# A vision-transformer block on one core: the head rebuilt and the first normalisation shared over three engines

## What was changed

The loads are put in another order: the six input pieces first (the small rows between the third and the fourth), then both halves of the values' weights. TensorE runs eight matmuls on constants before the first input. The position rows are formed by GpSimd, their high and low part stacked in one tensor, so that one matmul adds them. The values' weights are split by GpSimd, ScalarE and DVE together. In the first normalisation DVE computes a scale and a shift and ScalarE applies them; the second stays one DVE operation, behind semaphores of its own. The passes of the values that take the weights' low part come last. ScalarE issues two of the layout transfers of the last tile and does the first two exponentials ahead of the queries of the next pair. The second half of the ternary weights is formed in two pieces, and the first two output sums are put among the last low parts of the hidden layer. Renamed semaphores and buffers are left out below, and so is the changed order of the banks.

```diff
-        onehot, PT = overlay(("onehot", [SEQ, TOKENS], F32R), ("PT", [128, 2, BLOCKS * SEQ], F32))
...
...
+        def laid_out(queue, i, m, key, row, rows_of):
+            at = 64 * (m // 2 % 2) + key
+            queue.wait_ge(v_ready, 2 * i + 2)
+            queue.dma_start(Vc[at:at + rows_of, m // 4 * 2 + m % 2, :],
+                            Vt[row:row + rows_of, i, :]).then_inc(vc_ready, 16)
...
-                if k == KP - 1:
-                    sp.dma_start(pos_sb[:, :], pos).then_inc(ld_small, 16)
+                sp.dma_start(xw_sb[:, k, :], xw[k]).then_inc(ld_xw[k], 16)
+                if k == 2:
+                    sp.dma_start(pos_sb[0:KEYS, :], pos[0:KEYS, :]).then_inc(ld_small, 16)
+                    sp.dma_start(pos_sb[KEYS:SEQ, :], pos[KEYS:SEQ, :]).then_inc(ld_small, 16)
                     sp.dma_start(first_sb[0:1, :], cls).then_inc(ld_small, 16)
                     sp.dma_start(first_sb[1:SEQ, :], tok_bias.broadcast_to([SEQ - 1, DIM])).then_inc(ld_small, 16)
-                    sp.dma_start(wv_sb[:, 0, :], wv[:, 0, :]).then_inc(ld_wv[0], 16)
-                sp.dma_start(xw_sb[:, k, :], xw[k]).then_inc(ld_xw[k], 16)
-            sp.dma_start(wv_sb[:, 1, :], wv[:, 1, :]).then_inc(ld_wv[1], 16)
+            for k in range(KD):
+                sp.dma_start(wv_sb[:, k, :], wv[:, k, :]).then_inc(ld_wv[k], 16)
+            begin = 2 * KD * 256
+            sp.dma_start(wqk_sb[:, 0:begin], wqk[:, 0:begin]).then_inc(ld_wqk01, 16)
...
-                sp.wait_ge(v_ready, 2 * i + 2)
-                for m, key, row, rows_of in value_copies(i):
-                    at = 64 * (m // 2 % 2) + key
-                    sp.dma_start(Vc[at:at + rows_of, m // 4 * 2 + m % 2, :],
-                                 Vt[row:row + rows_of, i, :]).then_inc(vc_ready, 16)
+                for n, copy in enumerate(value_copies(i)):
+                    if i < NT - 1 or n % 2 == 0:
+                        laid_out(sp, i, *copy)
...
             pool.affine_select(out=onehot[:, :], in_=onehot[:, :].bitcast(F32), compare_op=ALU.not_equal, fill=1.0, base=0,
+                               pattern=[[0, IMAGES], [-1, SEQ]], channel_multiplier=1).then_inc(onehot_hi, 1)
+            pool.wait_ge(onehot_hi, 1)
+            pool.affine_select(out=onehot[:, :], in_=onehot[:, :].bitcast(F32), compare_op=ALU.not_equal, fill=1.0, base=-64,
                                pattern=[[0, IMAGES], [-1, SEQ]], channel_multiplier=1).then_inc(consts_ready, 1)
...
+            pool.wait_ge(ld_small, 64)
+            pool.tensor_tensor(first_sb[:, :], first_sb[:, :], pos_sb[:, :], ALU.add).then_inc(add_ready, 1)
+            pool.wait_ge(add_ready, 1)
+            pool.tensor_copy(first[0:SEQ, :], first_sb[:, :]).then_inc(fh_done, 1)
+            pool.wait_ge(fh_done, 1)
+            pool.tensor_tensor(first[64:ROWS, :], first_sb[:, :], first[0:SEQ, :].bitcast(F32),
+                               ALU.subtract).then_inc(first_ready, 1)
...
-            for i in range(NT):
-                inverse_root(i, rs0)
+            pool.wait_ge(first_ready, 1)
+            pool.wait_ge(ld_wv[0], 16)
+            pool.tensor_copy(wv_hi[:, 0, :], wv_sb[:, 0, :]).then_inc(wv0_done, 1)
+            def values_weights_lo(k):
+                pool.wait_ge((wv0_done, wv1_done)[k], 1)
+                pool.tensor_tensor(wv_lo[:, k, 512:FF], wv_sb[:, k, 512:FF], wv_hi[:, k, 512:FF].bitcast(F32),
+                                   ALU.subtract).then_inc(wvb_ready, 1)
+            inverse_root(0, rs0)
+            inverse_root(1, rs0)
+            values_weights_lo(0)
+            inverse_root(2, rs0)
+            values_weights_lo(1)
+            inverse_root(3, rs0)
+            inverse_root(4, rs0)
...
         def _(act):
-            def values_weights_hi(k):
-                act.wait_ge(ld_wv[k], 16)
-                act.activation(wv_hi[:, k, :], wv_sb[:, k, :], ACT.Copy).then_inc(wvh_done, 1)
-            for k in range(KP):
-                if k == KP - 1:
-                    values_weights_hi(0)
-                act.wait_ge(ld_xw[k], 16)
-                act.activation(xw_hi[:, k, :], xw_sb[:, k, :], ACT.Copy).then_inc(xwh_done, 1)
-            values_weights_hi(1)
-            for i, (t, n) in enumerate(TILES):
+            def embedded(i):
+                n = TILES[i][1]
                 act.wait_ge(stat_done, i + 1)
                 act.activation(h0[0:n, i, :], B[i][0:n, 0:DIM], ACT.Copy).then_inc(h_ready, 1)
-                if 2 <= i < 4:
-                    transposed_hi(act, i - 2)
+            def normalised(i, h, rt, shift):
+                t = i % NT
+                n = TILES[t][1]
+                act.wait_ge(shift_ready, i + 1)
+                act.wait_ge(h_ready, i + 1)
+                act.activation(xn[0:n, t, :], h[0:n, t, :], ACT.Identity, bias=shift[0:n, t:t + 1],
+                               scale=rt[0:n, t:t + 1]).then_inc(xn_done, 1)
+            def normalised0(i):
+                normalised(i, h0, rt0, shift0)
...
-            for i in range(2, NT):
-                transposed_hi(act, i)
-                values_out(i - 2)
+            for k in range(KP):
+                act.wait_ge(ld_xw[k], 16)
+                act.activation(xw_hi[:, k, :], xw_sb[:, k, :], ACT.Copy).then_inc(xwh_done, 1)
+            embedded(0)
+            embedded(1)
+            act.wait_ge(ld_wv[1], 16)
+            act.activation(wv_hi[:, 1, :], wv_sb[:, 1, :], ACT.Copy).then_inc(wv1_done, 1)
+            normalised0(0)
+            normalised0(1)
+            transposed_hi(act, 0)
+            embedded(2)
+            transposed_hi(act, 1)
+            normalised0(2)
+            embedded(3)
+            transposed_hi(act, 2)
+            values_out(0)
+            embedded(4)
+            normalised0(3)
+            values_out(1)
+            transposed_hi(act, 3)
+            normalised0(4)
+            transposed_hi(act, 4)
+            values_out(2)
...
+                if j == 0:
+                    exponentials(j, 0)
+                    exponentials(j, 1)
...
-                    if j < PAIRS:
+                    if 1 <= j < PAIRS:
                         exponentials(j, h)
+                if j == 0:
+                    for n, copy in enumerate(value_copies(NT - 1)):
+                        if n % 2:
+                            laid_out(act, NT - 1, *copy)
                 if 2 <= j < 6:
...
-        def hidden_lo(dve):
+        def hidden_lo(dve, finished):
             t0, t1, _, _ = FFN_CHUNKS[1]
             for f in range(FT):
+                if f >= 6:
+                    finished(f - 6)
...
-                if k == KP - 1:
-                    dve.wait_ge(ld_small, 48)
-                    dve.tensor_tensor(first_sb[:, :], first_sb[:, :], pos_sb[:, :], ALU.add).then_inc(add_ready, 1)
-                    dve.wait_ge(add_ready, 1)
-                    dve.tensor_copy(first_hi[:, :], first_sb[:, :]).then_inc(fh_done, 1)
-                    dve.wait_ge(fh_done, 1)
-                    dve.tensor_tensor(first_lo[:, :], first_sb[:, :], first_hi[:, :].bitcast(F32),
-                                      ALU.subtract).then_inc(first_ready, 1)
-                    values_weights_lo(0)
                 dve.wait_ge(xwh_done, k + 1)
                 dve.tensor_tensor(xw_lo[:, k, :], xw_sb[:, k, :], xw_hi[:, k, :].bitcast(F32),
                                   ALU.subtract).then_inc(xw_ready, 1)
-            values_weights_lo(1)
+            def values_weights_lo(k):
+                dve.wait_ge((wv0_done, wv1_done)[k], 1)
+                dve.tensor_tensor(wv_lo[:, k, 0:512], wv_sb[:, k, 0:512], wv_hi[:, k, 0:512].bitcast(F32),
+                                  ALU.subtract).then_inc(wva_ready, 1)
...
                 dve.wait_ge(rstd_ready, i + 1)
                 if i < NT:
-                    dve.wait_ge(h_ready, i + 1)
+                    dve.tensor_scalar(shift[0:n, t:t + 1], mv[0:n, t, 0:1], w, -1.0,
+                                      ALU.mult, ALU.mult).then_inc(shift_ready, 1)
                 else:
                     dve.wait_ge(xt_done, i - NT + 1)
-                dve.tensor_scalar(xn[0:n, t, :], h[0:n, t, :], mv[0:n, t, 0:1], w,
-                                  ALU.subtract, ALU.mult).then_inc(xn_done, 1)
+                    dve.tensor_scalar(xn[0:n, t, :], h1[0:n, t, :], mv[0:n, t, 0:1], w,
+                                      ALU.subtract, ALU.mult).then_inc(xn_late, 1)
                 yield
...
-            for i in range(NT + 1):
-                together(*([variance(i, B[i][0:TILES[i][1], 0:DIM])] if i < NT else []),
-                         *([normalise(i - 1, h0, rs0, rt0)] if i else []))
-                if 2 <= i < NT:
-                    transposed_lo(i - 2)
+            def variance0(i):
+                return variance(i, B[i][0:TILES[i][1], 0:DIM])
+            def refine0(i):
+                return refine(i, rs0, rt0, shift0)
+            together(variance0(0))
```

(138 more changed lines are left out.)

## The program it belongs to

```python
h = concat([cls, einsum('bnd,ed->bne', patches, W) + b]) + pos     # patches: 768 wide
h = h + attn(layernorm(h))
#   q, k, v = W_Q x + b_Q, W_K x + b_K, W_V x + b_V
#   s = where(tril, q k / 8, -1e5);  out = W_O (softmax(s) applied to v) + b_O
h = h + ffn(layernorm(h))
#   relu(x quantize(W1) + b1) quantize(W2) + b2,  quantize(W) = clip(round(W / (mean|W| + eps)), -1, 1)
layernorm(x) = (x - mean(x)) / sqrt(var(x) + 1e-5)
```

## Where the time went without the edit

| | before |
|---|---|
| median of three runs | 129.2 us |
| the profiled execution | 130.19 us, its span 128.4 us |
| TensorE busy (matmul) | 114.4 us, 89% of the span |
| DVE, ScalarE, GpSimd busy | 81.5, 64.7, 64.0 us |
| chain that ended last | TensorE 65%, DMA 9%, ScalarE 8%, SyncE's queue 8%, DVE 5% |
| granted TensorE clock | 0.9 or more of full speed in all 40 slices of the span |

### Its profile

How to read it: one execution, slowest core, us unless ns; L and a number is a source line. 1 busy time by engine, 2 the same in 40 slices (tenths; PEclk the granted TensorE clock), 3 DMA queues, 4 the chain that set the end, 5 groups by cost and what they waited for, 6 DMA issues and landing times.

```text
span 128.4 us, 4183 instructions
## 1 busy us (share of the span) xinstructions
PE 114.4 (89%) x1726; PEld 105.5 (82%) x1726; DVE 81.5 (63%) x205; ACT 64.7 (50%) x138; POOL 64.0 (50%) x91
## 2 busy tenths in 40 slices
PE   0499599999799969599999999999999996999990
PEld 0499577778786869499999999998999995999980
DVE  0369786991098579667767687878217988107372
ACT  3462823559812534347566665744330139667640
POOL 7000014499200970969999999547101238698000
PEclk9999999999999999999999999999999999999999
DMA  4999999924344444200000000000000000000006
GB/s 128 298 362 379 433 430 435 387 72 106 72 117 98 83 105 88 65 8 3 5 5 5 0 5 5 0 5 5 3 5 0 0 0 5 0 0 0 5 0 189
DMA packets 3982, 12.55 MB, mean 98 GB/s; under 512 B 915, under 2 KB 1581, under 8 KB 3452
## 3 DMA queue, kind: packets, MB, share of 16 engines
q1 hardware_dynamic: 3964, 12.29, 28.8%
HBM read 9.25 MB, written 0.61 MB: 77 GB/s over the span
## 4 chain that ended last, share of the span: by engine, by line
PE 65%; DMA 9%; ACT 8%; SPq 8%; DVE 5%; issue 2%; POOL 1%; DVEq 0%
PE bank L799 15%; PE bank L878 10%; PE bank L741 8%; DMA wv_sb<-in_wv 7%; PE bank L857 7%; PE bank L936 7%; SPq L260 6%; PE bank L922 5%; PE bank L827 4%; PE bank L841 3%; PE bank L716 3%; ACT below L400 3%; DMA Vc<-Vt 2%; PE bank L725 2%; SPq L243 2%
## 5 line engine op out<-in xcount | busy, mean ns | idle before, releaser
L287 POOL TENSOR_TENSOR rs<-ve,power 128x1 f32<-128x1 f32 (+1 forms) x10 | 6.3, 634 | 32.7 <-DVE ve L528 32.7
L799 PE MATMUL bank<-xn_hi,wqk_hi 128*128 128x296 f32 x64 | 20.4, 318 | 0.7 <-ACT qk L423 0.7
L320 POOL TENSOR_TENSOR SM<-SM,top 128x296 f32<-128x296 f32 x16 | 11.6, 746 | 15.6 <-DVE top L632 15.1
L799 PE MATMUL bank<-xn_lo,wqk_hi 128*128 128x296 f32 x64 | 19.2, 299 | 0.0
L799 PE MATMUL bank<-xn_hi,wqk_lo 128*128 128x296 f32 x64 | 19.1, 298 | 0.0
L716 PE MATMUL bank<-xw_hi 128*128 128x256 f32 (+1 forms) x30 | 7.5, 347 | 6.5 <-ACT xw_hi L388 5.0
L799 PEld LDWEIGHTS bank<-xn_hi,wqk_hi 128*128 128x128 f32 x64 | 12.0, 188 | 1.4 <-ACT qk L423 0.9
L423 ACT ACTIVATE qk<-bank,cols 128x296 f32<-128x296 f32 x16 | 8.0, 512 | 10.1 <-PE bank L799 10.1
L741 PE MATMUL bank<-wv_split,xn_hi 128*128 128x512 f32 (+1 forms) x40 | 12.9, 404 | 0.0
L429 ACT ACTIVATE z_hi<-bank,cols 128x296 fp32r<-128x296 f32 x16 | 7.3, 505 | 10.2 <-PE bank L857 10.2
L325 POOL TENSOR_TENSOR probs<-probs,rinv 128x296 f32<-128x296 f32 x16 | 10.8, 692 | 3.0 <-DVE rinv L643 3.0
(11 more groups left out here) (87 smaller groups left out, 335.1 us busy)
## 6 DMA issues: line engine op xcount, KB each, us to landing
xw_sb<-in_xw SPq DMA_DIRECT2D x6, 424.0 KB, 6.3
w_sb<-in_w SPq DMA_DIRECT2D x2, 1024.0 KB, 12.2
Vc<-Vt SPq DMA_DIRECT2D x13, 128.0 KB
wqk_sb<-in_wqk SPq DMA_DIRECT2D x1, 1536.0 KB, 16.1
wv_sb<-in_wv SPq DMA_DIRECT2D x2, 512.0 KB, 9.1
wo_sb<-in_wo SPq DMA_DIRECT2D x1, 1024.0 KB, 18.1
wqk_sb<-in_wqk SPq DMA_DIRECT2D x1, 512.0 KB, 9.3
out<-late SPq DMA_DIRECT2D x4, 128.0 KB, 1.8
```

The lines of the kernel that those rows point to most:

```text
L320: pool.tensor_tensor(d, d, each(top[:, h, :]), ALU.subtract).then_inc(sub_ready, 1)
L799: last = mm(J_BANK[half][:, 0:HALF], a[:, w], b[:, k, tok], start=(m == 0), stop=(m == len(terms) - 1))
```

## Measured

The edit cost 2.0% of the run time.

| | before | after |
|---|---|---|
| median | 129.1 us (128.92 to 129.53) | 131.8 us (131.06 to 132.17) |
| ratio, 95% interval | 1 | 1.0197 (1.0143 to 1.0251) |
| the profiled execution, its span | 130.19 us, 128.4 us | 132.0 us, 129.9 us |
| TensorE, DVE, ScalarE, GpSimd busy | 114.4, 81.5, 64.7, 64.0 us | 117.3, 82.7, 66.0, 73.4 us |

The kernel became 2.7 us slower. Medians are taken over all executions, while ratios and their intervals leave out those that fell into a slower state of the core, so the two can differ by some 0.5%.

What follows compares the result with a forecast made beforehand. TensorE was taken to bound the kernel from 54.06 us on, so only an earlier first attend counts: near 50.2 us, gaining 3.8 us. 129.2 - 3.8 = 125.4 us, range 124.0 to 127.5.

Steps and rivals of the forecast that it cites:

- Inputs first save 2.8 us: Head: with inputs loaded first, the sixth input piece lands at 11.4 us, its low part ends about 13.4, 2.8 us earlier.
- The position rows as one matmul: Head, embedding of tiles: the single K=128 position matmul saves about 0.3 us on each tile.
- The first values near 19 us: Head, TensorE: the first values pass starts near 19 us instead of 23.10, 4.1 us earlier.
- Transposes of tiles 2 to 4 stall: First normalisation: serial handovers between statistics, ScalarE and DVE stall TensorE 0.5 to 0.8 us each, about 2 us given back.
- Queries at 32.4 us: End of the head: ScalarE's sums and queries release TensorE near 32.4 us instead of 34.54.
- The layout transfers start 3.4 us earlier: SyncE's queue: copies of V tiles start about 3.4 us earlier, the last landing near 49.3 us.
- the 1.3 us reckoned for two fewer: SyncE's queue: two fewer V copies to issue, at about 0.65 us each, save 1.3 us.
- Some 17.7 us from the queries to the first attend: TensorE before attend: some 16.7 us of work plus about a microsecond of stall, so attend near 50.2 us.
- The tail changes little: After attend: two early output sums save perhaps 0.2 us; the second normalisation was already DVE's.
- The opposite case: Head: GpSimd's wv copy delays inverse roots, handovers stall every transpose, ScalarE issues more; 4 us given back, 129.9 us; slower 0.03.

Runs made afterwards that it cites:

- second profile: The kernel before, unchanged, profiled a second time because its first profiled execution lay 1 us above the median; measured 128.94 us.

## Afterwards

### Why the prediction was wrong

The forecast was 125.4 us, 3.8 us faster. The kernel took 131.8 us, 2.7 us slower.

**The main cause is the order of a few lines on DVE.** In the changed head DVE refines tiles 3 and 4 (the last two of five, counted from 0), that is, forms their scale and shift, only after the low part of the tile before. That low part needs the transposition of the tile before. So the transpositions chain to one another through ScalarE's high part, DVE's low part, three small DVE operations and ScalarE's application: 4.18 and 3.41 us from one to the next, where the kernel before had 1.6. Refining tiles 3 and 4 ahead of those low parts, and nothing else, brought the changed kernel from 131.8 to 128.89 us (from 1.0197 to 0.9989 of before); the same late order put alone into the kernel before took it from 129.1 to 134.72 us.

Step by step:

- *Inputs first save 2.8 us: the sixth piece's low part at about 13.4 us.* Right, and a little better: 12.89 us, against 16.19.
- *The position rows as one matmul save 0.3 us a tile.* Right in kind; tiles finished 0.82 us apart instead of 1.33.
- *The first values near 19 us.* Right: 19.66 us, against 23.10 in the first profile of before and 22.29 in the second.
- *Transposes of tiles 2 to 4 stall by 0.5 to 0.8 us each, about 2 us given back.* This is the step that failed. The serial hand-over was seen, but priced as three small stalls; between the last three transpositions it is a loop, and TensorE pays what each turn is longer than its own 1.6 us of work. From the first values to the fifth transposition the changed kernel took 10.68 us, the kernel before 4.63 (second profile): 6.05 us were given back, not 2. The two turns of the loop are 2.6 and 1.8 of it; the other 1.7 were lost before the third transposition, of which more below. TensorE itself stood idle for 2.2 and 1.6 us before the fourth and fifth.
- *Queries at 32.4 us.* 37.23, which is the failed step passed on: ScalarE's sums and queries follow the last transposition as before.
- *The layout transfers start 3.4 us earlier.* They started at 27.38 us, no earlier than before (27.26 and 26.45). ScalarE copies out the second half of tile 0's values only behind its application of tile 3, which the loop holds until 26.27 us. Thirty-five issues took 24.90 us, 37 took 25.15; but within the 24.90 SyncE's queue stood still for 1.33 us (32.61 to 33.94), until ScalarE had copied out the second tile's values. With the order turned, where no such gap shows, 35 took 23.79 us, so the 1.3 us reckoned for two fewer is right. The transfers still ended before attend needed them, since attend was late itself.
- *Some 17.7 us from the queries to the first attend.* Right: 17.93 us; in the two profiles of before, 19.5 and 19.2, with the wait for the layout transfers in them. So 1.3 us of the 3.5 lost at the queries came back.
- *The tail changes little, perhaps 0.2 us shorter.* Right that it is little: from attend to the end 74.7 us, against 74.3 and 74.2, so slightly longer.

The opposite case named in the prediction, 129.9 us, had the hand-overs stalling every transposition, which is what happened; its other half was wrong, since GpSimd's copy of a wv half ended at 13.79 us, 0.8 us before the first root was asked for.

**What made each turn longer still** is contention with GpSimd. A refining step of one column took 1.24 us while GpSimd subtracted for 1.27, and 0.14 us when GpSimd's weight splits were held back until the normalisation was over. With that alone the turns shrank to 2.57 us and the kernel took 130.48 us (1.0078 of before). With the order turned as well it took 129.06 (0.9936), against 128.89 (0.9989) for the order alone; the intervals overlap, and the fifth transposition came equally long after the first tile's embedding. So the collisions are shown to cost time only where the loop puts them on the path. The page "SBUF — State Buffer" of the Trainium skill says, under "Who interferes with whom", that a DVE instruction with two SBUF inputs contends with a GpSimd instruction that reads SBUF, and that the order of issue decides which of the two is blocked. The trace agrees: the step that refines the second tile ends together with the subtraction that began just before it,

```profile
15.99 1.28 POOL L316 TENSOR_TENSOR wv_split<-wv_sb,wv_split 128x512 fp32r<-128x512 f32 x1
16.05 1.23 DVE L595 SCALAR_TENSOR_TENSOR rt<-rs,ve 128x1 f32<-128x1 f32 x1 [0.54 <-POOL rs L308]
```

while with the order turned a low part, which reads one input from PSUM, took its usual 0.41 us beside another such subtraction.

**The shared normalisation is not the cause.** With DVE applying it as before, the kernel took 131.27 us.

**Why the mended order only draws level.** With the order turned the first values start at 19.69 us, 2.6 us earlier than in the second profile of before, yet the fifth transposition comes at 26.97 against 26.85, and the first attend at 51.69 where 50.2 was forecast. In that trace DVE takes the low part of its share of the values' weights (1.20 us, beside GpSimd's) before it refines the third tile, whose root is ready at 19.5 us but whose refining begins at 21.23; TensorE then waits 0.92 and 0.45 us for tiles. In the kernel before, that weight work was over before the second tile's statistics. This is read from the trace; no run here took it away.

### What to carry to other kernels

Where several engines hand tiles round, write down for each tile which engine's next instruction stands behind which other tile's last one: the order of one engine's instructions can close a loop between tiles, and then every tile costs the whole length of the loop, not a stall. Starting a stage earlier gains only what its slowest loop lets through. Price a small operation inside such a loop with what may run beside it on the neighbouring engine, not with its duration alone.

### What the runs showed of the hardware

A one-column DVE operation held the chain for 1.24 us beside GpSimd's subtraction and for 0.14 without it; a DVE subtract-and-multiply of 128x256 with one tensor in SBUF went from 0.41 to 1.45 us beside a subtraction of 1.26.

TensorE's granted clock fell to 0.50 after stretches of partial idleness: in the changed kernel, after 1.21 us of work in 2, where nothing waited for it, and with the late order alone in the kernel before, where 18 passes took 6.19 us against 4.2 and later work came 1.4 us later in the trace. With the order turned it stayed at 1.00 after 1.18 us of work in 2; what decides it is not shown here.

The layout transfers leave SyncE's queue 0.67 to 0.68 us apart: 37 in 25.15 and 24.84 us in the kernel before, 35 in 23.79 with the order turned. The changed kernel's 24.90 us for 35 contain a wait of 1.33 us for values, so the length of such a queue row is not its issue rate until its gaps are looked at.
